# Group 1 of the second feed-forward prepared in the last score slots, and the silu table loaded ahead of the join

## The chip, the cores and the metric

The kernel runs on the 8 cores of one Trainium2 chip. Each core computes 256 of the 2 x 1024 tokens; there is no traffic between cores. The time is that of the slowest core, in device microseconds. Engines: PE (matrix products), ACT (activations and copies), DVE and POOL (element by element), SP (here only issues DMA transfers).

## The reference

A layer of three residual blocks, D = 512, H = 2048:

```
x = x + 0.5 * ffn(layernorm(x))
x = x + mix(layernorm(x) * gamma + beta)
x = x + 0.5 * ffn(layernorm(x))

ffn(x) = fwht(silu(x @ W1.T) * (x @ W3.T)) @ W2.T       # fwht: Walsh-Hadamard transform of length H
mix: w = sigmoid((xn @ Wx) @ Ww + bw), k = xn @ Wk, v = xn @ Wv, r = sigmoid(xn @ Wr)
     state = (1 - w_t) * state + k_t v_t^T ; y_t = r_t @ state ; out = y @ Wout
```

## The kernel before

**Precision by splitting.** Products are made from two rounded parts of each operand. A weight block arrives by DMA in float32 (`raw`), ACT copies it into the rounding type (`hi`), and DVE or POOL subtracts (`lo = raw - hi`). PE then issues three matmuls where one would do: hi x hi, hi x lo, lo x hi.

**Groups.** The hidden dimension of a feed-forward is cut into NG = 8 groups of 256. A group g has three parts m: the up weights W1 (m = 0) and W3 (m = 1), and the down weights W2 (m = 2, already transformed by the Hadamard matrix, `w2p`). In the second feed-forward (`second_feed_forward`) the raw parts lie in `group_raw(g % 2)`, and the split parts of even groups in `wb` (`wb0`), those of odd groups in `ffn_wb` (`wb1`). For group g, PE runs `up(n, 0)`, `up(n, 1)` with n = g (for each half h = 0, 1: 12 matmuls into the bank `ffn_gate`, then 12 into `ffn_lin`) and `downs(n - 1)` (12 matmuls of 512 columns). Group 0's ups are different (`up_first`): they take the raw float32 weights from the space `early` as they are, in plain float32 passes, and so need no split.

**Who prepares what.** `high_part(g, m)` on ACT makes the hi part; POOL makes the lo parts for m = 0 and 1, and DVE `down_low(g)` for m = 2. Between those, each of ACT and DVE handles the hidden tile (n, h): ACT silu from `ffn_gate`, DVE product with `ffn_lin`, ACT hi part, DVE lo part (`ffn_hid_lo`). Each engine takes its instructions in the written order; semaphores hold it where data or a free place is missing. SP issues the loads of group g when `down_low(g - 2)` is done (`down_lo`) and, for g > 2, when POOL has finished the ups of group g - 2 (`up_lo`).

**Around the join.** The mixing block ends in numbered slots s = 0 to END - 1 = 26. In each, PE interleaves a score level (while there are any) with a projection (`FILL[s]`), ACT and DVE take what it leaves. The last slots hold projections of `v` and products of keys and values. Behind them come the state outputs, the output projection, the residual, the layer norm of the two own token tiles and their transposes; ACT copies these into `first_xt` (plain) and `xt` (hi). Then the second feed-forward starts with `up_first`. SP loads group 0's ups into `early[:, 4]` as soon as the last decay projection (slot 21) is done, and group 1's three parts into `group_raw(1)` when both key-value sums are done (`state_done`). Group 1's hi and lo parts are made in the second feed-forward, like those of the others. The silu of hidden tile (0, 0) is the first use of that function since the sigmoids of the mixing, so ACT loads a table ahead of it.

Of the kernel before, what the change touches and what calls it, by code (L numbers as in the profile page):

```python
# [20 lines left out]
ALU = mybir.AluOpType  # L21
ACT = mybir.ActivationFunctionType
# [830 lines left out]
def second_feed_forward(nc, block, signals, sh, mix, w1g, w3g, w2p, raw_loaded, out):  # L853
# [9 lines left out]
    with ExitStack() as ctx:  # L863
# [36 lines left out]
        added = sem("added")  # L900
        stored = sem("stored")

        PARTS = [(g, m) for g in range(NG) for m in range(3)][2:]


        LAST = [(t, slice(D // 2 * i, D // 2 * (i + 1)), (down, gate)[i][t]) for t in range(tiles) for i in range(2)]
# [3 lines left out]
            return PARTS.index((g, m)) + 1  # L910

        def ups_lo(g, m):
            return 2 * g + m + 1 - 2

        @block.sync
        def _(sp):
            for g in range(2, NG):

                sp.wait_ge(up_lo, ups_lo(g - 2, 1)) if g > 2 else None
                sp.wait_ge(down_lo, g - 1)  # L920
                for m in range(3):
                    sp.dma_start(raw[g % 2][m], (w1g, w3g, w2p)[m][g]).then_inc(raw_loaded[m][g % 2], 16)
            for i, (t, cols, psum) in enumerate(LAST):
                sp.wait_ge(added, (NG - 1) * tiles + i + 1)
                sp.dma_start(out[:, t, cols], sh.x[:, t, cols]).then_inc(stored, 16)
            sp.wait_ge(stored, 16 * len(LAST))

        @block.gpsimd
        def _(pool):
            for g in range(1, NG):  # L930
                for m in range(2):

                    pool.wait_ge(weights_hi, parts_hi(g, m))
                    nc.gpsimd.tensor_tensor(w_lo[g % 2][m], raw[g % 2][m], w_hi[g % 2][m],  # L934
                                            ALU.subtract).then_inc(up_lo, 1)

        @block.tensor
        def _(pe):
            def up(n, h):
                cols = slice(h * P, (h + 1) * P)  # L940
                for m, (psum, done, used) in enumerate(((gate[h], gate_done, silu_done), (lin[h], lin_done, hid_done))):
                    hi, lo = w_hi[n % 2][m], w_lo[n % 2][m]
                    if h == 0:
                        pe.wait_ge(up_lo, ups_lo(n, m))
                    pe.wait_ge(used, HT * n + h - 1)
                    for k in range(KD):
                        nc.tensor.matmul(psum[:, 0:width], hi[:, k, cols], xt_hi[:, k, :], start=(k == 0), stop=False)  # L947
                        nc.tensor.matmul(psum[:, 0:width], hi[:, k, cols], xt_lo[:, k, :], start=False, stop=False)  # L948
                        last = nc.tensor.matmul(psum[:, 0:width], lo[:, k, cols], xt_hi[:, k, :],
                                                start=False, stop=(k == KD - 1))  # L950
                    last.then_inc(done, 1)
# [64 lines left out]

            up_first()
            pe.wait_ge(*mix["xt"])
            for n in range(NG):
                if n:  # L1020
                    up(n, 0)
                    up(n, 1)
                if n:
                    downs(n - 1)
            last_downs()

        @block.scalar
        def _(act):
            def hidden_tile(n, h):
                act.wait_ge(gate_done, HT * n + h + 1)  # L1030
                if n:

                    act.wait_ge(hid_done, HT * n + h - 1)
                nc.scalar.activation(silu[:, h, :], gate[h][:, 0:width], ACT.Silu).then_inc(silu_done, 1)
                act.wait_ge(hid_done, HT * n + h + 1)
                if n >= 2:

                    act.wait_ge(down_done, tiles * n - tiles)
                nc.scalar.activation(hid_hi[:, n % 2, h, :], hid[:, h, :], ACT.Copy).then_inc(hi_done, 1)

            def high_part(g, m):
                b = g % 2
                if g >= 2:

                    if m < 2:
                        act.wait_ge(lin_done, HT * (g - 1))
                    else:
                        act.wait_ge(down_done, tiles * (g - 1))

                act.wait_ge(raw_loaded[m][b], 16 * (g // 2 + 1) - (16 if b == 0 and m < 2 else 0))  # L1050
                nc.scalar.activation(w_hi[b][m], raw[b][m], ACT.Copy).then_inc(weights_hi, 1)  # L1051

            act.wait_ge(*mix["out"])
            high_part(0, 2)
            for n in range(NG):
                g = n + 1
                for h in range(HT):
                    if g < NG and (h == 0 or n):
                        high_part(g, h)
                    if h == 0 and n == 0:  # L1060
                        high_part(g, 1)
                    hidden_tile(n, h)
                if g < NG:
                    high_part(g, 2)
# [40 lines left out]
                nc.vector.tensor_tensor(xt, xt, psum[:, cols], ALU.add).then_inc(added, 1)  # L1105


def mixing(nc, block, signals, sh, ffn1, w1g, w3g, w2p, next_loaded, wo_in, masks_in, in_history_in, early, mix_split):

# [39 lines left out]
    with ExitStack() as ctx:  # L1151
# [3 lines left out]
        def sem(name):  # L1155
            return signals.enter_context(nc.semaphore(f"mix_{name}"))
# [9 lines left out]
        kh = [kh_space[:, HIST * (1 - i):HIST * (2 - i)] for i in range(2)]  # L1166

        first_ups = [early[:, 4, 2 * D * m:2 * D * (m + 1)].rearrange("p (k c) -> p k c", c=GH) for m in range(2)]
        first_xt = early[:, 5, 0:2 * D].rearrange("p (k t) -> p k t", t=OWN)

        ktok_space = sh.x[:, OT:, :].rearrange("p n d -> p (n d)")
        ktok = [ktok_space[:, HIST * p:HIST * (p + 1)] for p in range(NPAIR)]
# [56 lines left out]
        next_xn_ready = sem("next_xn_ready")  # L1229
        next_transposed = sem("next_transposed")  # L1230
        next_copied = sem("next_copied")
        next_hi_ready = sem("next_hi_ready")
        next_xt_ready = sem("next_xt_ready")

# [12 lines left out]
        @block.sync  # L1247
        def _(sp):
            sp.wait_ge(*ffn1["mix_lo"])
            sp.dma_start(wo_raw, wo_in).then_inc(wo_loaded, 16)  # L1250
            sp.wait_ge(*ffn1["down"])
            sp.dma_start(masks[:, :, :], masks_in).then_inc(masks_loaded, 16)
            sp.dma_start(in_history[:, :], in_history_in).then_inc(history_loaded, 16)

            sp.wait_ge(proj_done, use_of["decay", NPAIR - 1, 1] + 1)
            for m, src in enumerate((w1g, w3g)):
                sp.dma_start(first_ups[m], src[0]).then_inc(group_loaded[m], 16)

            sp.wait_ge(kt_done, 2 * NPAIR)
            sp.dma_start(sh.group_raw(0)[2], w2p[0]).then_inc(next_loaded[2][0], 16)  # L1260

            sp.wait_ge(state_done, U)
            for m in range(3):
                sp.dma_start(sh.group_raw(1)[m], (w1g, w3g, w2p)[m][1]).then_inc(next_loaded[m][1], 16)

        @block.gpsimd
        def _(pool):
# [205 lines left out]
        def _(act):  # L1473
# [71 lines left out]
            for s in range(max(SLOTS, END)):  # L1545
                u, l = divmod(s, L)
                if s < SLOTS and l >= ON_DVE:
                    keep_scores(u, l)
                if s < END:
                    if FILL[s][0] == "v":  # L1550
                        v_tile(FILL[s][1])
                    else:
                        projected(FILL[s])
                for t in T_AT.get(s, ()):
                    z_tile(t)
                if s == AT["own", 1, 2]:

                    act.wait_ge(wo_loaded, 16)
                    act.wait_ge(proj_done, use_of["own", 1, 0] + 1)
                    nc.scalar.activation(w_hi[WO], wo_raw, ACT.Copy).then_inc(wo_hi_ready, 1)  # L1560
                if s in KT_AT:
                    key_tokens(*KT_AT[s])
            for u in range(U):

                act.wait_ge(state_done, u + 1)
                nc.scalar.activation(state[:, 2 * u:2 * u + 2, :], sum_banks[u][:, 0:P], ACT.Copy).then_inc(state_ready, 1)
            for u in range(U):
                y_high(u)
            for j in range(OT):
                act.wait_ge(next_transposed, j + 1)  # L1570
                nc.scalar.activation(first_xt[:, :, j * P:(j + 1) * P], row[j][:, :].rearrange("p (k t) -> p k t", k=KD),
# [4 lines left out]
        def _(dve):  # L1576
# [101 lines left out]
            for s in range(max(SLOTS, END)):  # L1678
# [8 lines left out]
                if s < END:  # L1687
# [3 lines left out]
                        key_scaled(FILL[s])  # L1691
                    if FILL[s][0] == "v" and OT <= FILL[s][1] < OT + NPAIR:
                        scan(FILL[s][1] - OT)
            for u in range(U):
                dve.wait_ge(yhi_ready, u + 1)
                hi, lo = (part[:, 2 * u:2 * u + 2, :] for part in yt)
# [27 lines left out]
            for j in range(OT):  # L1724
                next_low(j)
    return {"xt": (next_xt_ready, OT), "first_ups": (first_ups, first_xt, next_copied), "first_loaded": group_loaded,
            "second_row": (row[1], next_xn_ready, next_transposed), "out": (out_done, OT), "residual": (res_done, OT)}


def build(nc, x, in_history, w1g, w3g, w2t, wxt, ww, wk, wv, wr, wo, bw, gamma, beta, had, ident, masks, out):  # L1730
# [5 lines left out]
    with ExitStack() as ctx:  # L1736
# [6 lines left out]
        block = ctx.enter_context(nc.Block())  # L1743
        ffn1 = first_feed_forward(nc, block, ctx, sh, x, w1g, w3g, w2t, wxt, ww, had, ident, gamma, beta, bw, w2p, wxw,
                           (wr_v, wk_v, wxw, wv_v), early, mix_w, mix_split)
        mix = mixing(nc, block, ctx, sh, ffn1, w1g, w3g, w2p, raw_loaded, wo_v, masks, in_history, early, mix_split)
        second_feed_forward(nc, block, ctx, sh, mix, w1g, w3g, w2p, raw_loaded, out.rearrange("(n p) d -> p n d", p=P))


# [51 lines left out]
```

## Time and profile before

| | |
|---|---|
| median of 3 runs | 488.15 us (488.07 to 488.15) |
| the profiled execution: its time, its span | 488.04 us, 486.3 us (core 5, the slowest) |
| spans of the 8 cores | 484.0 to 486.3 us |
| PE busy | 473.9 us (97% of the span), 2578 matmuls |
| DVE, ACT, POOL busy | 292.6, 163.8, 95.8 us |
| second feed-forward, from its first matmul | from 411.72 us on |

The span runs from the first to the last instruction of core 5; the execution's own time is 1.7 us longer. PE's share includes stretches in which matmuls are issued more slowly than they could be, so the places where it waits are read from the waits and the timeline.

### The profile page before, as it was taken

Reading aid. Unit: us, or ns where it says so; the run is one execution under the profiler, and the core shown is the slowest. Engines: PE = TensorE matmul, PEld = TensorE weight load, DVE = VectorE, ACT = ScalarE, POOL = GpSimd, SP = SyncE. Lnnn points to the kernel's source line nnn. Section 1 sums busy time; section 2 is a strip of 40 time slices with the busy share of each in tenths; the row PEclk is TensorE's granted clock in tenths of the full one; section 3 lists DMA queues with packets and bytes.
Section 4 is the critical chain, followed back from the end, with each engine's and each line's share of the span. In section 5 each row is a group of like instructions: output and inputs, shape, how many; then the busy total and the mean of one; then the engine's idle time right before and its main releaser. Section 6 shows DMA issues by size and latency. Waiting matters only on the chain.

```text
span 486.3 us, 6495 instructions; the slowest of 8 cores (484.0 to 486.3 us)
## 1 busy us (share of the span) xinstructions
PE 473.9 (97%) x2578; PEld 399.2 (82%) x2578; DVE 292.6 (60%) x450; ACT 163.8 (34%) x255; POOL 95.8 (20%) x41
## 2 busy tenths in 40 slices
PE   5999999999999999999999999999999999899997
PEld 1478888888888888888888889988898887899997
DVE  2489897897552433443353689976584206588664
ACT  0273354336602230221222413433223121655441
POOL 0000000003700312070325523000000000366740
PEclk9899999999999999999999999999999999999999
DMA  8996035442480112020062021000000223458621
GB/s 232 288 296 189 1 84 154 101 138 66 151 261 0 43 44 86 1 86 1 4 168 88 1 86 61 1 2 0 1 0 1 88 50 126 116 149 255 198 64 43
DMA packets 27725, 45.30 MB, mean 93 GB/s; under 512 B 1584, under 2 KB 16688, under 8 KB 27440
## 3 DMA queue, kind: packets, MB, share of 16 engines
q1 hardware_dynamic: 27696, 44.90, 31.4%
q8 instruction: 20, 0.33, 0.3%
q14 instruction: 9, 0.07, 0.1%
HBM read 39.13 MB, written 5.77 MB: 92 GB/s over the span
## 4 chain that ended last, share of the span: by engine, by line
PE 92%; DVE 3%; ACT 2%; POOL 1%; issue 1%; DMA 1%; SPq 0%; DVEq 0%; ACTq 0%
PE mix_pj L1277 9%; PE ffn_gate L483 6%; PE ffn_down L518 6%; PE ffn_lin L483 6%; PE ffn_gate L481 6%; PE ffn_gate L482 6%; PE ffn_lin L482 6%; PE ffn_down L517 6%; PE ffn_down L516 6%; PE ffn_lin L481 6%; PE mix_row L1277 5%; PE ffn_down L457 4%; PE mix_lv L1353 3%; POOL ffn_wb L934 1%; PE ffn_lin L947 1%; PE ffn_lin L948 1%
## 5 line engine op out<-in xcount | busy, mean ns | idle before, releaser
L719 DVE TENSOR_TENSOR x<-x,ffn_down 128x512 f32<-128x512 f32 x64 | 43.4, 687 | 28.2 <-PE ffn_down L518 28.2
L700 DVE TENSOR_TENSOR ffn_hid<-ffn_silu,ffn_lin 128x512 f32<-128x512 f32 x32 | 22.0, 687 | 60.4 <-PE ffn_lin L483 54.1
L1277 PE MATMUL mix_pj<-xt,mix_w 128*128 128x256 f32 (+1 forms) x336 | 55.4, 318 | 0.0
L1277 PEld LDWEIGHTS mix_pj<-xt,mix_w 128*128 128x128 f32 x336 | 47.0, 189 | 3.9
L934 POOL TENSOR_TENSOR ffn_wb<-raw,ffn_wb 128x1024 fp32r<-128x1024 f32 x8 | 19.9, 2498 | 125.9 <-ACT ffn_wb L1051 125.9
L679 DVE TENSOR_TENSOR early<-early 128x1024 f32<-128x1024 f32 x32 | 38.7, 1221 | 0.5
L582 ACT ACTIVATE ffn_silu<-ffn_gate 128x512 f32<-128x512 f32 x32 | 19.0, 594 | 54.2 <-PE ffn_gate L483 54.2
L430 POOL TENSOR_TENSOR wb<-raw,wb 128x1024 fp32r<-128x1024 f32 x4 | 11.1, 2807 | 127.1 <-ACT wb L562 127.1
L481 PE MATMUL ffn_gate<-xt,wb 128*128 128x512 f32 x64 | 25.3, 395 | 0.0
L457 PE MATMUL ffn_down<-early 128*128 128x512 f32 x32 | 18.6, 740 | 6.9 <-DMA early<-in_ww 4.8
L481 PE MATMUL ffn_gate<-xt,ffn_wb 128*128 128x512 f32 x64 | 25.0, 391 | 0.0
L483 PE MATMUL ffn_gate<-xt,ffn_wb 128*128 128x512 f32 x64 | 24.9, 389 | 0.0
L482 PE MATMUL ffn_gate<-xt,wb 128*128 128x512 f32 x64 | 24.9, 389 | 0.0
L483 PE MATMUL ffn_lin<-xt,ffn_wb 128*128 128x512 f32 x64 | 24.9, 389 | 0.0
L483 PE MATMUL ffn_gate<-xt,wb 128*128 128x512 f32 x64 | 24.9, 389 | 0.0
L481 PE MATMUL ffn_lin<-xt,wb 128*128 128x512 f32 x64 | 24.9, 389 | 0.0
L482 PE MATMUL ffn_lin<-xt,wb 128*128 128x512 f32 x64 | 24.9, 389 | 0.0
L483 PE MATMUL ffn_lin<-xt,wb 128*128 128x512 f32 x64 | 24.9, 389 | 0.0
L481 PE MATMUL ffn_lin<-xt,ffn_wb 128*128 128x512 f32 x64 | 24.9, 389 | 0.0
L482 PE MATMUL ffn_lin<-xt,ffn_wb 128*128 128x512 f32 x64 | 24.9, 389 | 0.0
L482 PE MATMUL ffn_gate<-xt,ffn_wb 128*128 128x512 f32 x64 | 24.9, 389 | 0.0
L1277 PE MATMUL mix_row<-mix_w,xt 128*128 128x512 f32 x96 | 24.1, 400 | 0.0
(225 smaller groups left out, 1161.9 us busy)
## 6 DMA issues: line engine op xcount, KB each, us to landing
raw<-in_w1g SPq DMA_DIRECT2D x15, 512.0 KB, 5.5
raw<-in_w3g SPq DMA_DIRECT2D x15, 512.0 KB, 6.9
raw<-w2p SPq DMA_DIRECT2D x14, 512.0 KB, 5.8
early<-in_w2t SPq DMA_DIRECT2D x4, 1024.0 KB, 10.8
w2p<-ffn_wb_f SPq DMA_DIRECT2D x8, 384.0 KB, 5.9
early<-in_wxt SPq DMA_DIRECT2D x4, 256.0 KB, 6.6
early<-in_ww SPq DMA_DIRECT2D x4, 256.0 KB, 7.2
x<-in_x SPq DMA_DIRECT2D x4, 256.0 KB, 6.4
```

The source lines that it names most:

```text
L457: last = nc.tensor.matmul(down[m][:, :], wx_sb[:, k, m * P:(m + 1) * P], ww_sb[:, k, :], start=(k == 0), stop=(k == KD - 1))
L481: nc.tensor.matmul(psum[:, :], hi[:, k, cols], xt_hi[c][:, k, :], start=(k == 0), stop=False)
L482: nc.tensor.matmul(psum[:, :], hi[:, k, cols], xt_lo[c][:, k, :], start=False, stop=False)
L483: last = nc.tensor.matmul(psum[:, :], lo[:, k, cols], xt_hi[c][:, k, :], start=False, stop=(k == KD - 1))
L516: nc.tensor.matmul(down[t][:, :], hh[:, h, cols], hi[:, h, :], start=(h == 0), stop=False)
L517: nc.tensor.matmul(down[t][:, :], hh[:, h, cols], lo[:, h, :], start=False, stop=False)
L518: last = nc.tensor.matmul(down[t][:, :], hl[:, h, cols], hi[:, h, :], start=False, stop=(h == HT - 1))
L679: nc.vector.tensor_tensor(dst[:, :, i], src[:, :, 0], src[:, :, 1], (ALU.add, ALU.subtract)[i]).then_inc(flown, 1)
L700: nc.vector.tensor_tensor(hid[:, h, :], silu[:, h, :], lin[h][:, :], ALU.mult).then_inc(hid_done, 1)
L719: nc.vector.tensor_tensor(xt, xt, down[t][:, :], ALU.add).then_inc(added, 1)
L934: nc.gpsimd.tensor_tensor(w_lo[g % 2][m], raw[g % 2][m], w_hi[g % 2][m], ALU.subtract).then_inc(up_lo, 1)
L1277: last = nc.tensor.matmul(psum, lhs[a][:, kk, lcols], rhs[e][:, kk, rcols], start=(i == 0), stop=(i == len(steps) - 1))
```

## The change

Four edits belong together.

1. **Group 1's ups are loaded earlier and elsewhere.** SP issues them directly behind group 0's ups, into `early[:, 5]` (`second_ups`), where Wx and Ww lay at the start of the program. Behind `state_done` only group 1's down part is loaded. `first_xt`, which lay in `early[:, 5]`, moves to `sh.x[:, OT:OT + 2]`, the place of the key tokens.
2. **They are split in the mixing.** In slot END - 2 ACT makes both hi parts into `mix_w[:, WK]` (`second_split`), the place of the key weights; DVE makes both lo parts behind its last slot. POOL makes none for group 1 any more, ACT two fewer in the second feed-forward.
3. **The silu table is loaded ahead**, by a silu of 4 columns into `pad`, which ACT runs after the last `y_high` and before the transposes of the next block.
4. **Waits.** PE waits once for `second_lo` behind `up_first`; `up(1, .)` takes `second_split` and does not wait for POOL. SP waits for `up_lo` only from g = 4 on, since `raw` of group 1's ups is not in use: the loads of group 3 wait for `down_low(1)` alone.

The diff, without its numbering of parts:

```
         @block.sync
             for g in range(2, NG):
-                sp.wait_ge(up_lo, ups_lo(g - 2, 1)) if g > 2 else None
+                if g > 3:
+                    sp.wait_ge(up_lo, ups_lo(g - 2, 1))
                 sp.wait_ge(down_lo, g - 1)
...
         @block.gpsimd
-            for g in range(1, NG):
+            for g in range(2, NG):
                 for m in range(2):
                     pool.wait_ge(weights_hi, parts_hi(g, m))
...
             def up(n, h):
-                    hi, lo = w_hi[n % 2][m], w_lo[n % 2][m]
-                    if h == 0:
+                    hi, lo = mix["second_split"][m] if n == 1 else (w_hi[n % 2][m], w_lo[n % 2][m])
+                    if h == 0 and n > 1:
                         pe.wait_ge(up_lo, ups_lo(n, m))
...
             up_first()
             pe.wait_ge(*mix["xt"])
+            pe.wait_ge(mix["second_lo"], 2)
...
             for n in range(NG):
                 g = n + 1
                 for h in range(HT):
-                    if g < NG and (h == 0 or n):
+                    if 2 <= g < NG:
                         high_part(g, h)
-                    if h == 0 and n == 0:
-                        high_part(g, 1)
                     hidden_tile(n, h)
...
-        first_xt = early[:, 5, 0:2 * D].rearrange("p (k t) -> p k t", t=OWN)
+        first_xt = sh.x[:, OT:OT + 2, :].rearrange("p n d -> p (n d)").rearrange("p (k t) -> p k t", t=OWN)
+        second_ups = [early[:, 5, 2 * D * m:2 * D * (m + 1)].rearrange("p (k c) -> p k c", c=GH) for m in range(2)]
+        second_split = [[mix_w[:, WK, i].rearrange("p k d -> p (k d)")[:, 2 * D * m:2 * D * (m + 1)].rearrange(
+            "p (k c) -> p k c", c=GH) for i in range(2)] for m in range(2)]
...
+            for m, src in enumerate((w1g, w3g)):
+                sp.dma_start(second_ups[m], src[1]).then_inc(second_loaded[m], 16)
...
             sp.wait_ge(state_done, U)
-            for m in range(3):
-                sp.dma_start(sh.group_raw(1)[m], (w1g, w3g, w2p)[m][1]).then_inc(next_loaded[m][1], 16)
+            sp.dma_start(sh.group_raw(1)[2], w2p[1]).then_inc(next_loaded[2][1], 16)
...
+                if s == END - 2:
+                    for m in range(2):
+                        act.wait_ge(second_loaded[m], 16)
+                        nc.scalar.activation(second_split[m][0], second_ups[m], ACT.Copy).then_inc(second_hi, 1)
...
             for u in range(U):
                 y_high(u)
+            nc.scalar.activation(sh.pad[:, 0:KD], neg_bw[:, :], ACT.Silu).then_inc(silu_table, 1)
...
+            for m in range(2):
+                dve.wait_ge(second_hi, m + 1)
+                nc.vector.tensor_tensor(second_split[m][1], second_ups[m], second_split[m][0],
+                                        ALU.subtract).then_inc(second_lo, 1)
```

How it moves ACT's instructions, from the last slots of the mixing to the first groups of the feed-forward. Before, with `raw<-mix_row` the v projections, `x<-mix_kt` the key tokens, `wb<-mix_lv` `y_high`, and L1051 `high_part`:

```order
L1483 ACTIVATE raw<-mix_row 128x512
L1566 ACTIVATE mix_state<-mix_state_sum 128x128
L1566 ACTIVATE mix_state<-mix_kt 128x128
L1537 ACTIVATE wb<-mix_lv 128x512 x2
L1571 ACTIVATE early<-mix_row 128x4x128
L184 ACTIVATE xt<-mix_row 128x4x128
L1571 ACTIVATE early<-mix_row 128x4x128
L184 ACTIVATE xt<-mix_row 128x4x128
L1027 UNCONDITIONAL_BRANCH
L1051 ACTIVATE wb<-raw 128x1024
L1051 ACTIVATE ffn_wb<-raw 128x1024 x2
L1034 ACT_TABLE_LOAD
```

And of the change, first the last slots of the mixing:

```order
L1544 ACTIVATE x<-mix_kt 128x512
L1494 ACTIVATE raw<-mix_row 128x512
L1544 ACTIVATE x<-mix_kt 128x256
L1577 ACTIVATE mix_w<-early 128x1024 x2
L1494 ACTIVATE raw<-mix_row 128x512
L1581 ACTIVATE mix_state<-mix_state_sum 128x128
```

then from `y_high` to the first silu of the feed-forward:

```order
L1548 ACTIVATE wb<-mix_lv 128x512 x2
L1585 ACT_TABLE_LOAD
L1585 ACTIVATE pad<-mix_neg_bw 128x4
L1588 ACTIVATE x<-mix_row 128x4x128
L184 ACTIVATE xt<-mix_row 128x4x128
L1588 ACTIVATE x<-mix_row 128x4x128
L184 ACTIVATE xt<-mix_row 128x4x128
L1030 UNCONDITIONAL_BRANCH
L1054 ACTIVATE wb<-raw 128x1024
L1037 ACTIVATE ffn_silu<-ffn_gate 128x256
```

Two copies and the table load have left the place between `high_part(0, 2)` and the first silu; they stand before the last v projection and behind `y_high`.

SP's transfers before, from the loads of group 0's ups to those of group 2:

```order
L1257 DMA early<-in_w1g 128x1024
L1257 DMA early<-in_w3g 128x1024
L1260 DMA raw<-w2p 128x1024
L1264 DMA raw<-in_w1g 128x1024
L1264 DMA raw<-in_w3g 128x1024
L1264 DMA raw<-w2p 128x1024
```

And of the change:

```order
L1267 DMA early<-in_w1g 128x1024
L1267 DMA early<-in_w3g 128x1024
L1269 DMA early<-in_w1g 128x1024
L1269 DMA early<-in_w3g 128x1024
L1272 DMA raw<-w2p 128x1024
L1275 DMA raw<-w2p 128x1024
```

The number of transfers is the same; two of them have moved ahead of group 0's down part. Of POOL's 14 subtractions in the second feed-forward the first two are gone. PE's matmuls and their order are unchanged.

## Rows read from the trace of the kernel before

**Rows 1.** The page, part 4: shares of the chain that ended last, by engine.
```profile
PE 92%; DVE 3%; ACT 2%; POOL 1%; issue 1%; DMA 1%; SPq 0%; DVEq 0%; ACTq 0%
```

**Rows 2.** Waits of PE on core 5, 372 to 487 us: total, times, longest.
```profile
PE ffn_gate L947 <- ACT ffn_silu L1034: 1.3, 1, 1.3
PE ffn_lin L947 <- POOL ffn_wb L934: 0.5, 1, 0.5
```

**Rows 3.** Timeline of ACT, core 5: start, duration (us), engine, line, operation [idle before].
```profile
417.03 2.01 ACT L1051 ACTIVATE ffn_wb<-raw 128x1024 fp32r<-128x1024 f32 x2
419.06 1.28 ACT L1034 ACT_TABLE_LOAD   x1
420.35 0.39 ACT L1034 ACTIVATE ffn_silu<-ffn_gate 128x256 f32<-128x256 f32 x1
...
424.95 1.04 ACT L1051 ACTIVATE wb<-raw 128x1024 fp32r<-128x1024 f32 x1
...
427.07 1.05 ACT L1051 ACTIVATE wb<-raw 128x1024 fp32r<-128x1024 f32 x1
```

**Rows 4.** Timeline of PE, core 5, 418 to 440 us.
```profile
418.55 1.06 PE L1012 MATMUL ffn_lin<-early 128*128 128x128 f32 x8
...
427.27 0.39 PE L965 MATMUL ffn_down<-wb,ffn_hid_hi 128*128 128x512 f32 x1
...
430.01 0.28 PE L947 MATMUL ffn_gate<-xt,wb 128*128 128x256 f32 x1
...
431.42 0.28 PE L947 MATMUL ffn_lin<-xt,wb 128*128 128x256 f32 x1
...
440.03 0.39 PE L947 MATMUL ffn_lin<-xt,ffn_wb 128*128 128x256 f32 x1
```

**Rows 5.** Timeline of POOL, core 5, 415 to 440 us.
```profile
418.17 4.84 POOL L934 TENSOR_TENSOR ffn_wb<-raw,ffn_wb 128x1024 fp32r<-128x1024 f32 x2 [116.32 <-ACT ffn_wb L1051]
426.06 5.04 POOL L934 TENSOR_TENSOR wb<-raw,wb 128x1024 fp32r<-128x1024 f32 x2 [3.05 <-ACT wb L1051]
432.29 2.39 POOL L934 TENSOR_TENSOR ffn_wb<-raw,ffn_wb 128x1024 fp32r<-128x1024 f32 x1 [1.19 <-ACT ffn_wb L1051]
437.57 2.40 POOL L934 TENSOR_TENSOR ffn_wb<-raw,ffn_wb 128x1024 fp32r<-128x1024 f32 x1 [2.89 <-ACT ffn_wb L1051]
```

**Rows 6.** Timeline of POOL on core 3, the same stage.
```profile
432.41 5.92 POOL L934 TENSOR_TENSOR ffn_wb<-raw,ffn_wb 128x1024 fp32r<-128x1024 f32 x2 [1.48 <-ACT ffn_wb L1051]
```

**Rows 7.** Timeline of DVE, core 5.
```profile
417.25 1.23 DVE L1089 TENSOR_TENSOR wb<-raw,wb 128x1024 fp32r<-128x1024 f32 x1 [0.32 <-ACT wb L1051]
...
432.51 3.25 DVE L1089 TENSOR_TENSOR wb<-raw,wb 128x1024 fp32r<-128x1024 f32 x1
```

**Rows 8.** Timeline of SP's DMA queue, core 5.
```profile
418.50 0.33 SPq L922 DMA_DIRECT2D raw<-in_w1g  x1
418.87 0.43 SPq L922 DMA_DIRECT2D raw<-in_w3g  x1
...
436.68 0.43 SPq L922 DMA_DIRECT2D raw<-w2p  x1
442.67 0.33 SPq L922 DMA_DIRECT2D raw<-in_w1g  x1
```

**Rows 9.** DMA issues, 418 to 426 us: KB, us from issue to landing.
```profile
raw<-in_w1g SPq DMA_DIRECT2D x1, 512.0 KB, 4.9
raw<-in_w3g SPq DMA_DIRECT2D x1, 512.0 KB, 6.8
```

**Rows 10.** DMA issues, 435 to 442 us.
```profile
raw<-w2p SPq DMA_DIRECT2D x1, 512.0 KB, 7.1
```

**Rows 11.** Timeline of ACT, core 5, end of the mixing.
```profile
397.38 0.60 ACT L1483 ACTIVATE raw<-mix_row 128x512 f32<-128x512 f32 x1 [2.12 <-PE mix_row L1277]
...
410.98 0.60 ACT L1571 ACTIVATE early<-mix_row 128x512 f32<-128x512 f32 x1 [7.22 <-PE mix_row L1428]
```

**Rows 12.** Timeline of DVE, core 5, end of the mixing.
```profile
401.05 0.69 DVE L1697 TENSOR_TENSOR wb<-mix_lv,wb 128x512 fp32r<-128x512 f32 x1 [10.25 <-ACT wb L1537]
```

More of the change, by code:

```diff
@@ L901, in second_feed_forward @@
         stored = sem("stored")
-        PARTS = [(g, m) for g in range(NG) for m in range(3)][2:]
+        PARTS = [(g, m) for g in range(NG) for m in range(3) if g >= 2 or m == 2]
         LAST = [(t, slice(D // 2 * i, D // 2 * (i + 1)), (down, gate)[i][t]) for t in range(tiles) for i in range(2)]
@@ L912, in ups_lo @@
         def ups_lo(g, m):
-            return 2 * g + m + 1 - 2
+            return 2 * (g - 2) + m + 1
         @block.sync
@@ L1048, in high_part @@
                         act.wait_ge(down_done, tiles * (g - 1))
-                act.wait_ge(raw_loaded[m][b], 16 * (g // 2 + 1) - (16 if b == 0 and m < 2 else 0))
+                act.wait_ge(raw_loaded[m][b], 16 * (g // 2 + (m == 2)))
                 nc.scalar.activation(w_hi[b][m], raw[b][m], ACT.Copy).then_inc(weights_hi, 1)
@@ L1105, in _, with mixing @@
                 nc.vector.tensor_tensor(xt, xt, psum[:, cols], ALU.add).then_inc(added, 1)
-def mixing(nc, block, signals, sh, ffn1, w1g, w3g, w2p, next_loaded, wo_in, masks_in, in_history_in, early, mix_split):
+def mixing(nc, block, signals, sh, ffn1, w1g, w3g, w2p, next_loaded, wo_in, masks_in, in_history_in, early, mix_w, mix_split):
     U = NPAIR // 2
@@ L1231, in mixing @@
         next_copied = sem("next_copied")
+        second_loaded = [sem(f"second_loaded{m}") for m in range(2)]
+        second_hi = sem("second_hi")
+        second_lo = sem("second_lo")
+        silu_table = sem("silu_table")
         next_hi_ready = sem("next_hi_ready")
@@ L1726, in mixing @@
     return {"xt": (next_xt_ready, OT), "first_ups": (first_ups, first_xt, next_copied), "first_loaded": group_loaded,
+            "second_split": second_split, "second_lo": second_lo,
             "second_row": (row[1], next_xn_ready, next_transposed), "out": (out_done, OT), "residual": (res_done, OT)}
@@ L1745, in build @@
                            (wr_v, wk_v, wxw, wv_v), early, mix_w, mix_split)
-        mix = mixing(nc, block, ctx, sh, ffn1, w1g, w3g, w2p, raw_loaded, wo_v, masks, in_history, early, mix_split)
+        mix = mixing(nc, block, ctx, sh, ffn1, w1g, w3g, w2p, raw_loaded, wo_v, masks, in_history, early, mix_w, mix_split)
         second_feed_forward(nc, block, ctx, sh, mix, w1g, w3g, w2p, raw_loaded, out.rearrange("(n p) d -> p n d", p=P))
```

## The prediction

> **What bounds the kernel now.** I read first the chain that ended last: PE holds 92% of it [rows 1]. So only places count where PE stands still, and the change touches one stage, the start of the second feed-forward. Next come PE's waits in that stage, where the reader is to see two: 1.3 us in front of the gate matmuls of `up(1, 0)`, ended by ACT's first silu, and 0.5 us in front of its lin matmuls, ended by POOL [rows 2]. The timelines then say what was late. On ACT, two hi copies of group 1 stand from 417.03 to 419.04, the table load from 419.06 to 420.34, the silu from 420.35 to 420.74 [rows 3]; PE's last plain matmul was issued by then, its group of eight beginning at 418.55 and ending at 419.61 [rows 4]. On POOL the two lo parts of group 1 end at 418.17 + 4.84 = 423.01 [rows 5].
>
> Behind these, I look for what is nearly late, since a PE that starts sooner meets it. POOL's lo parts of group 2 end at 426.06 + 5.04 = 431.10; PE takes the second of them at 431.42, 0.3 us later [rows 4, 5]. For group 3, the second lo part ends at 437.57 + 2.40 = 439.97 and PE's lin group starts at 440.03 [rows 4, 5]. A lin group follows its gate group by 431.42 - 430.01 = 1.41 us, and a `downs` takes 430.01 - 427.27 = 2.74 [rows 4]; so PE would have been ready for `up(3, 0)`'s lin at 431.42 + 3 x 1.41 + 2.74 + 1.41 = 439.8. That is a third, hidden stall of 0.2 us. The preparation chain of groups 2 and 3 runs level with PE, and this decides the prediction.
>
> **The change, part by part.**
>
> *What leaves the path at the join.* Without the copies and the table load the first silu can run at 417.03, a moment after its gate bank (the group in front of 418.55's is done, since the table load hid that). Its hidden product waits for DVE's `down_low(0)`, which ends at 417.25 + 1.23 = 418.48 [rows 7]. PE reaches `up(1, 0)` at about 419.5 and needs the silu for the gate and the product for lin, 1.4 us later; both are there. POOL has no part in it. So `up(1, 0)` starts at 419.5 without a stall.
>
> One term is weighed against the notes. The row shows the silu table at 1.28 us, and 420.35 - 419.04 = 1.31 us between the neighbours on ACT [rows 3]. The Trainium skill, ScalarE: Activation LUTs, section What ACT_TABLE_LOAD costs, puts a switch of sets at 1.28 us for the load and 1.38 us for a drain. By that figure the estimate of what leaves ACT's path would be 2.66 us instead of 1.3; the trace has room for the load alone. Either way the sum below stays, as ACT is then no longer what PE waits for.
>
> *What is added in the mixing.* ACT's two copies go in front of the last v projection's copy at 397.38, ahead of which ACT idles 2.12 us [rows 11]; two such copies take 2.01 [rows 3]. They fit with 0.1 us over. DVE's two lo parts, 1.23 us each by the nearest row, go into an idle time of 10.25 us [rows 7, 12]. If the copies slipped by 0.3 us, the last v tile would be late by 0.2 for the key-value sums behind it, and PE with it; the bounds are 0 and 0.3, and I take 0. The table load and the small silu, at most 1.28 + 0.39, go into 7.22 us of idle ACT ahead of 410.98 [rows 3, 11]. SP's two added loads are two that it had before; they come 18 us sooner, in slots where PE moves on the data of SBUF alone. All this is hidden. If the cover of the DMA were gone, ACT would wait in slot 25 with the v tile behind it.
>
> *Group 2: what is late next.* SP loads it when `down_low(0)` is done, at 418.50 as before, since nothing in front of that moves. The first part lands at 418.50 + 4.9 = 423.40, the second at 418.87 + 6.8 = 425.67 [rows 8, 9]. Before, ACT came to them only at 424.95 and 427.07 [rows 3], being late with group 1. Now it copies the first at about 423.5. POOL began 426.06 - 424.95 = 1.11 us behind that copy's start, so it begins at 424.6. The second copy, from 425.75 to 426.8, is ready before POOL is free. The pair took 5.04 us [rows 5] and ends at 429.65. PE, from 419.5 with 4 x 1.41 for `up(1, .)` and 2.74 for `downs(0)`, starts `up(2, 0)` at 427.9 and wants its lin at 429.3. It waits 0.4 us and starts at 429.7 instead of 431.42: a gain of **1.7 us**. The two stalls removed are not all earned, because the landing of group 2 caps it.
>
> *Group 3: the second cap.* SP may now load it at the end of `down_low(1)`, near 422.85: with the hidden tiles (0, .) out of the way at about 420.5, one copy of 1.05 and the 1.23 of DVE. It lands behind group 2's transfers, so I give its first part from 4.9 to 6.8 us: 427.75 to 429.65 [rows 9]. ACT has the hidden tile (1, 1) and `high_part(2, 2)` first and is free near 429.2. POOL's first lo part of group 3 thus starts between 430.3 and 430.8. DVE, which came to `down_low(2)` at 432.51 or 1.41 us after POOL's pair of group 2 [rows 5, 7], comes at 431.06, while POOL is at work. There the row shows 3.25 us for an operation of 1.23: DVE stood until POOL's operation ended at 434.68. The next silu's product, ACT's copy behind it and POOL's second lo part all follow, so that this ends 437.57 + 2.40 - 432.29 = 7.68 us after the first one's start. That gives 437.98 to 438.48. PE wants it at 429.7 + 3 x 1.41 + 2.74 + 1.41 = 438.08. It starts between 438.08 and 438.55 instead of 440.03. The bounds are gains of 1.95 and 1.5. I take the lower, because the queue is busy with group 2 until then: **1.5 us**.
>
> *Groups 4 to 7.* They had no stall on core 5 [rows 2], and all their triggers (POOL, `down_low`, PE's `downs`) move with PE. I count them at nothing.
>
> *The sum.* 488.04 - 1.5 = 486.54 for an execution like the profiled one. The median of the runs lies 0.11 above it, 488.15, which gives 486.65; I say **486.6 us**.
>
> **The rivals.**
>
> *A, as above:* 1.2 to 1.95 us gained, 486.2 to 487.0. For it: both caps come from landings and from an order of instructions that the change leaves alone.
>
> *B, no cap bites.* Faster landings remove both stalls. PE would come to `up(3, 0)`'s lin at 419.5 + 8 x 1.41 + 2 x 2.74 + 1.41 = 437.7, a gain of 2.3: 485.8. Against it: the second part would have to land 0.4 us sooner on the slowest core of the eight.
>
> *C, the early load of group 3 holds up group 2.* It is issued at 422.85, when group 2's second part has 2.8 us to go. If they share the engines, the second part lands later, and each us costs one us at `up(2, 0)`'s lin beyond the first 0.2. A landing after 428 leaves no gain; at 429.5 the kernel is 1.5 us slower, 489.6. Against it: a load issued at 442.67 met a transfer issued at 436.68 that still took 7.1 us, to 443.78, no longer than its like [rows 8, 10]. The Trainium skill, DMA: Bandwidth & Descriptors, section Two DMAs through the same engine are not ordered, says that descriptors of a queue start in order but are pipelined. By this rule some overlap is possible, and the overlap in the trace was 1.1 us only.
>
> *D, POOL and DVE fall into the costly order more often.* When POOL's first lo part begins before `down_low`, the pair spans 7.68 us; on core 3, where DVE came first, it took 5.92 [rows 6]. The difference of 1.8 us is more than PE's slack. Were groups 4 to 7 hit on the slowest core, 0.2 to 1.0 us would come back: 486.8 to 487.6. The order hangs on tenths: 431.06 against 430.8 above. The Trainium skill, SBUF — State Buffer, section SBUF: two separate sides, has the rule: the port pair of GpSimd and a DVE operation with two SBUF inputs goes whole to whichever starts first. The trace agrees with its 3.25 us.
>
> *E, nothing changes.* The chain of groups 2 and 3 would have to stand where it was, for example if the loads landed as late as ACT used to come (1.5 us later): 488.1.
>
> **How the numbers follow.** A 0.62, B 0.10, C 0.10, D 0.14, E 0.04. A measurement of this kernel tells about 0.2%, or 1.0 us, from no change: faster means below 487.2. A and B lie there, of D 0.06: 0.78. C splits into 0.05 and 0.05, D leaves 0.07 within and 0.01 slower, E 0.04 within: 0.16 within, 0.06 slower. The range takes A, B's middle and most of D: 485.9 to 487.5.
>
> **What the profile will show.** PE without a wait at `up(1, 0)`, which starts near 419.5; one table load near 403.8; ACT's two copies between 395.2 and 397.3 and its v copy still at 397.4. The first copy of group 2 starts near 423.5, named as waiting for the DMA. PE waits up to 0.4 us for POOL at `up(2, 0)`'s lin (429.7) and again at `up(3, 0)`'s (438.1 to 438.6). If PE never waits there, B is right; if group 2's second part takes over 8 us to land, C; if PE's waits for POOL come in groups 4 and later, D. The forecast is wrong if the starting point of the feed-forward itself moves, which the mixing's slots would show.

## The result and the profile after

| | before | after |
|---|---|---|
| median (range) of 5 executions each, us | 488.15 (488.07 to 488.78) | 486.64 (485.88 to 486.78) |
| ratio, 95% interval | | 0.9962 (0.9943 to 0.998) |
| profiled execution: time, span | 488.04, 486.3 | 485.88, 484.1 (core 6) |
| spans of the 8 cores | 484.0 to 486.3 | 480.6 to 484.1 |
| POOL busy | 95.8 | 89.1 |

The kernel became 1.5 us faster. The forecast was 486.6, and the time is inside its range. That agreement hides two terms of the wrong size, as the sections below show. The rows here are those of core 6, the slowest after; it is set against core 5 of before by counting from t0, the start of PE's last group of plain matmuls: 418.55 before, 418.08 after. (In the experiments some executions had one die at a lower clock and are left out, so medians there stand on 1 to 8 executions; of e2's profile the cores of the undisturbed die are used.)

PE's waits on core 6, from 372 us to the end (total, times, longest), against [rows 2]:

```profile
PE mix_row L1439 <- DVE xn L167: 0.5, 1, 0.5
PE ffn_gate L1014 <- ACT x L1588: 0.3, 1, 0.3
PE ffn_lin L949 <- POOL wb L936: 0.2, 1, 0.2
```

Both waits of `up(1, 0)` are gone. The first two rows here belong to the layer norm and stood before too, with the same 0.5 and 0.3; the last is new, in front of `up(2, 0)`'s lin group. ACT's timeline, against [rows 3, 11]:

```profile
394.67 2.01 ACT L1577 ACTIVATE mix_w<-early 128x1024 fp32r<-128x1024 f32 x2
396.91 0.60 ACT L1494 ACTIVATE raw<-mix_row 128x512 f32<-128x512 f32 x1 [0.22 <-PE mix_row L1288]
...
403.30 1.28 ACT L1585 ACT_TABLE_LOAD   x1
404.59 0.21 ACT L1585 ACTIVATE pad<-mix_neg_bw 128x4 f32<-128x4 f32 x1
...
416.57 0.38 ACT L1037 ACTIVATE ffn_silu<-ffn_gate 128x256 f32<-128x256 f32 x1
...
423.00 1.06 ACT L1054 ACTIVATE wb<-raw 128x1024 fp32r<-128x1024 f32 x1 [1.94 <-DMA raw<-in_w1g]
...
425.14 1.05 ACT L1054 ACTIVATE wb<-raw 128x1024 fp32r<-128x1024 f32 x1
...
428.51 1.04 ACT L1054 ACTIVATE ffn_wb<-raw 128x1024 fp32r<-128x1024 f32 x1
```

The two copies of slot 25 end at 396.68 and the v copy follows 0.2 us later, on time: ACT waits for PE there, on all eight cores. The table load lies in the idle time behind `y_high`. The first silu starts 1.5 us ahead of t0 instead of 1.8 us behind it (420.35 - 418.55). The copies of group 2 start at 423.00 and 425.14. The first is now held by the DMA. Group 3's first copy follows at 428.51. PE, against [rows 4]:

```profile
418.89 0.36 PE L949 MATMUL ffn_gate<-xt,mix_w 128*128 128x256 f32 x1
...
427.35 0.28 PE L949 MATMUL ffn_gate<-xt,wb 128*128 128x256 f32 x1
...
429.15 0.39 PE L949 MATMUL ffn_lin<-xt,wb 128*128 128x256 f32 x1 [0.23 <-POOL wb L936]
```

`up(1, 0)` starts 0.81 us after t0, on all eight cores; this is the pitch of the plain matmuls and no wait. At `up(2, 0)` the lin group starts 1.80 us behind the gate group where 1.41 is the usual distance: 0.4 us lost. (The profile's 0.2 counts only from the modelled end of the matmul before it.) POOL, against [rows 5]:

```profile
424.14 4.96 POOL L936 TENSOR_TENSOR wb<-raw,wb 128x1024 fp32r<-128x1024 f32 x2 [122.64 <-ACT wb L1054]
429.63 2.40 POOL L936 TENSOR_TENSOR ffn_wb<-raw,ffn_wb 128x1024 fp32r<-128x1024 f32 x1 [0.54 <-ACT ffn_wb L1054]
434.93 2.41 POOL L936 TENSOR_TENSOR ffn_wb<-raw,ffn_wb 128x1024 fp32r<-128x1024 f32 x1 [2.89 <-ACT ffn_wb L1054]
438.37 2.40 POOL L936 TENSOR_TENSOR wb<-raw,wb 128x1024 fp32r<-128x1024 f32 x1 [1.03 <-ACT wb L1054]
443.66 2.40 POOL L936 TENSOR_TENSOR wb<-raw,wb 128x1024 fp32r<-128x1024 f32 x1 [2.89 <-ACT wb L1054]
```

Its first work of the stage is group 2. That pair ends at 424.14 + 4.96 = 429.10, and PE's lin group starts at 429.15. Then comes group 3, whose second operation ends at 437.34, and group 4, whose two operations are also 5.3 us apart. DVE's `down_low` says why, against [rows 7]:

```profile
430.50 2.62 DVE L1090 TENSOR_TENSOR wb<-raw,wb 128x1024 fp32r<-128x1024 f32 x1
...
438.74 3.11 DVE L1090 TENSOR_TENSOR ffn_wb<-raw,ffn_wb 128x1024 fp32r<-128x1024 f32 x1
```

Both take far more than 1.2 us: they began 0.9 and 0.4 us behind an operation of POOL and stood until that ended. Group 3 had this order before too; in group 4 it is new. Before, on core 5, DVE came to it 0.25 us ahead of POOL, and POOL's pair spanned 5.76 us instead of the 7.69 of now:

```profile
441.38 1.22 DVE L1089 TENSOR_TENSOR ffn_wb<-raw,ffn_wb 128x1024 fp32r<-128x1024 f32 x1
```

```profile
441.63 5.76 POOL L934 TENSOR_TENSOR wb<-raw,wb 128x1024 fp32r<-128x1024 f32 x2 [1.66 <-ACT wb L1051]
```

What this costs is seen on PE in groups 3 and 4:

```profile
437.50 0.28 PE L949 MATMUL ffn_lin<-xt,ffn_wb 128*128 128x256 f32 x1
...
444.51 0.28 PE L949 MATMUL ffn_gate<-xt,wb 128*128 128x256 f32 x1
...
446.12 0.39 PE L949 MATMUL ffn_lin<-xt,wb 128*128 128x256 f32 x1
```

`up(3, 0)`'s lin starts at 437.50, 0.16 us behind POOL's end and 1.41 behind its gate group: no wait. `up(4, 0)`'s starts at 446.12, just behind POOL's 443.66 + 2.40 = 446.06, and 1.61 instead of 1.41 us behind its gate group: a wait of 0.2. The loads of groups 2 and 3, first SP's issues, then the times to landing of group 2's ups, then of group 3's first part:

```profile
418.03 0.33 SPq L924 DMA_DIRECT2D raw<-in_w1g  x1
...
422.35 0.33 SPq L924 DMA_DIRECT2D raw<-in_w1g  x1
```

```profile
raw<-in_w1g SPq DMA_DIRECT2D x1, 512.0 KB, 4.9
raw<-in_w3g SPq DMA_DIRECT2D x1, 512.0 KB, 5.8
```

```profile
raw<-in_w1g SPq DMA_DIRECT2D x1, 512.0 KB, 5.5
```

Against [rows 9], the second part of group 2 landed in 5.8 us instead of 6.8, though group 3 was now issued behind it. On core 1 of the same execution the same two loads took longer, on core 0 they took less. Core 1, then the first part on core 0:

```profile
raw<-in_w1g SPq DMA_DIRECT2D x1, 512.0 KB, 5.4
raw<-in_w3g SPq DMA_DIRECT2D x1, 512.0 KB, 6.9
```

```profile
raw<-in_w1g SPq DMA_DIRECT2D x1, 512.0 KB, 3.3
```

This difference between cores decides which of them waits, and it follows an order. For the same execution, the issue of group 2's first part, its time to landing, and the end of PE's last matmul from t0, all in us:

| cores | issued | landed after | end |
|---|---|---|---|
| 0, 1 | 416.19, 417.03 | 3.3, 5.4 | 62.4, 63.8 |
| 2, 3 | 417.46, 416.24 | 4.7, 3.4 | 63.2, 62.5 |
| 4, 5 | 417.60, 415.45 | 5.0, 3.3 | 63.8, 62.5 |
| 6, 7 | 418.03, 415.93 | 4.9, 3.2 | 63.4, 62.4 |

In each pair of neighbouring cores the one that issues first has its load after 3.2 to 3.4 us and never waits; the one that issues 0.8 to 2.2 us later has it after 4.7 to 5.4 and waits. The kernel before shows the same split (3.1 to 3.3 and 4.5 to 5.1), and so does the repeat of the change (3.1 to 3.4 and 4.4 to 5.0). Where the later core was 3.4 us behind its neighbour (core 6 in e3's profile), its load took 3.6 us and it did not wait. That the two loads of a pair hinder each other while both are under way fits all this, but no run set the offset of the cores, so the cause stays argued. The cores that are behind anyway fall back further, and the slowest core is one of them.

The next table gives, for each profile, the least and the largest value over the cores: the starts of two lin groups, and the end of PE's last matmul, all in us from t0, read from the cores' PE timelines.

| profile | `up(2, 0)` lin | `up(3, 0)` lin | end |
|---|---|---|---|
| before | 12.86 to 12.88 | 21.25 to 21.53 | 64.7 to 65.7 |
| after | 10.50 to 11.52 | 18.87 to 19.87 | 62.4 to 63.8 |
| after, again | 10.50 to 11.18 | 18.87 to 19.71 | 62.4 to 63.6 |
| e1 table only | 13.06 to 13.21 | 21.43 to 21.58 | 64.9 to 65.1 |
| e2 no early table (cores 4 to 7) | 10.50 to 11.27 | 18.88 to 20.02 | 62.4 to 64.1 |
| e3 group 3 held | 10.50 to 11.37 | 18.88 to 21.42 | 62.4 to 65.4 |
| e4 third copy | 10.50 to 11.18 | 18.87 to 19.74 | 62.4 to 63.8 |
| e5 low parts first | 10.52 to 11.36 | 18.89 to 19.71 | 62.4 to 63.2 |
| e6 group 2 early | 10.50 to 10.69 | 18.87 to 19.06 | 62.4 to 62.6 |
| e7 groups 2 and 3 early | 10.51 to 10.69 | 18.88 to 19.06 | 62.4 to 62.6 |

In the after row, cores 0, 3, 5 and 7 never wait for a weight. Cores 1, 2, 4 and 6 wait at group 2 and again later. The time is that of the slowest core.

### The profile page after: what moved, and what is told of

Same layout as the page of the kernel before. It is cut to its first block, busy times and chain, and to the rows that moved or that the text cites. A ratio compares the mean times of both kernels' runs of the same rounds, so it can differ in the third digit from the quotient of the medians.

```text
span 484.1 us, 6494 instructions; the slowest of 8 cores (480.6 to 484.1 us)
## 1 busy us (share of the span) xinstructions
PE 474.0 (98%) x2578; PEld 398.8 (82%) x2578; DVE 296.9 (61%) x452; ACT 163.4 (34%) x256; POOL 89.1 (18%) x39
## 4 chain that ended last, share of the span: by engine, by line
PE 92%; DVE 2%; DMA 2%; ACT 1%; POOL 1%; issue 1%; SPq 0%; DVEq 0%; ACTq 0%
PE mix_pj L1288 9%; PE ffn_down L516 6%; PE ffn_gate L481 6%; PE ffn_lin L481 6%; PE ffn_down L517 6%; PE ffn_gate L482 6%; PE ffn_lin L482 6%; PE ffn_down L518 6%; PE ffn_gate L483 6%; PE ffn_lin L483 6%; PE mix_row L1288 5%; PE ffn_down L457 4%; PE mix_lv L1364 3%; PE ffn_lin L949 1%; PE ffn_lin L951 1%; PE ffn_lin L950 1%
## 5 line engine op out<-in xcount | busy, mean ns | idle before, releaser
L936 POOL TENSOR_TENSOR wb<-raw,wb 128x1024 fp32r<-128x1024 f32 x6 | 14.6, 2434 | 130.3 <-ACT wb L1054 130.3
L430 POOL TENSOR_TENSOR wb<-raw,wb 128x1024 fp32r<-128x1024 f32 x4 | 11.1, 2806 | 126.7 <-ACT wb L562 126.7
```

## The experiments

e1 to e4 shared the executions of the kernel before (median 488.55), e5 to e7 and the change again another set (488.63).

**e1: the table alone.** On the kernel before:

```
                 y_high(u)
+            nc.scalar.activation(sh.pad[:, 0:KD], neg_bw[:, :], ACT.Silu).then_inc(silu_table, 1)
```

> The kernel before with one edit of the change alone: the silu table loaded behind y_high by a silu of 4 columns. Theory A (the join is held by POOL and the preparation chain): the first silu moves 1.3 us forward and PE's 1.3 us wait for it goes, but POOL's lo part of group 1's W3 still ends 4.84 us after it began, so the lin matmuls of up(1, 0) start where they did, 4.5 us after the last plain group; the time stays at 488.1 (within 0.2 us). Theory B (the table load is on the path): 1.3 us faster, 486.8.

Measured: 487.98 and 488.21, where the kernel before ran in 487.80 to 489.25 beside it. Two executions say little; the profile says that the stage did not become shorter (64.9 to 65.1 us, before 64.7 to 65.7), as theory A had it. The waits of PE on its slowest core:

```profile
PE ffn_gate L947 <- POOL ffn_wb L934: 1.2, 1, 1.2
PE ffn_lin L947 <- POOL ffn_wb L934: 0.9, 1, 0.9
```

The first silu started 0.4 us behind t0 (419.20 on this core) instead of 1.8, but the wait at the gate group is 1.2 us instead of 1.3: its releaser is now POOL's first lo part. POOL had been only 0.1 us ahead of the silu that the profile named [rows 2]. In [rows 5] this can be read: half of 4.84 us behind 418.17 is 420.6, against the silu's end at 420.74. The lin group, expected where it was, came 0.2 us later (t0 + 4.73 instead of 4.52), as POOL's pair took 5.05 us here. So the table load by itself was worth nothing, and my text, which gave the wait of 1.3 us to ACT alone, read only the last of two releasers.

**e2: the change without the early table.** The silu of 4 columns is left out:

```
-            nc.scalar.activation(sh.pad[:, 0:KD], neg_bw[:, :], ACT.Silu).then_inc(silu_table, 1)
```

> The changed kernel without the early silu, so that the table is loaded in front of the first silu of the second feed-forward again. Theory A: silu (0, 0) comes 1.3 us later, near 1.0 us before PE asks for its bank; the product and the lo part of the hidden tile have some us until downs(0). PE starts up(1, 0) without a wait or with one under 0.3 us, and what follows is capped by group 2: same as the changed kernel within 0.3 us (486.6). Theory B: all of 1.3 us comes back, 487.9.

Measured: 486.59, ratio 0.996 (0.9945 to 0.9974): the change's own. On core 5 of its profile, ACT:

```profile
417.02 1.28 ACT L1037 ACT_TABLE_LOAD   x1
418.31 0.38 ACT L1037 ACTIVATE ffn_silu<-ffn_gate 128x256 f32<-128x256 f32 x1
```

The silu ends at 418.69, t0 + 0.3, before PE asks at t0 + 0.8. The starts of `up(1, 0)` are 0.81 on every core. This half of the change neither gains nor costs: with the two copies gone, there is room for the load.

**e3: the loads of group 3 held.** SP waits until POOL has made group 2's first lo part:

```
+                if g == 3:
+                    sp.wait_ge(up_lo, ups_lo(2, 0))
                 sp.wait_ge(down_lo, g - 1)
```

> The changed kernel with SP's loads of group 3 held until POOL has made the first lo part of group 2, about where they were issued before the change (4 us later than in the changed kernel). Theory A: group 3's first part lands 4 us later, POOL's first lo part of group 3 begins near 14.8 us after the last plain group instead of 11.6; DVE's down_low(2) then comes first, the pair runs in its short order (5.9 us instead of 7.7) and PE's lin of up(3, 0) waits at most 0.5 us: 486.6 to 487.1. Rival C (the early load of group 3 slows group 2's landing): group 2's second part lands 0.5 us or more sooner than in the changed kernel, the wait of up(2, 0)'s lin goes, and the time is 486.2 or less.

Measured: 487.33, ratio 0.9975 (0.9963 to 0.9986), 0.7 us above e2 in the same set (the two intervals overlap a little). Rival C falls: with nothing of group 3 issued behind it, group 2's second part took 6.8 us on core 3, and the wait at `up(2, 0)`'s lin stayed (up to 11.37). The wait expected for group 3, at most 0.5 us, was too small. On core 3, in order of start, the issue, DVE's `down_low(2)` and ACT's first copy of group 3:

```profile
427.23 0.33 SPq L926 DMA_DIRECT2D raw<-in_w1g  x1
...
431.15 1.21 DVE L1092 TENSOR_TENSOR wb<-raw,wb 128x1024 fp32r<-128x1024 f32 x1
...
433.47 1.06 ACT L1056 ACTIVATE ffn_wb<-raw 128x1024 fp32r<-128x1024 f32 x1 [4.25 <-DMA raw<-in_w1g]
```

DVE did come first, and its 1.21 us is undisturbed. But ACT stood for the load until 433.47, 6.2 us behind the issue, and `up(3, 0)`'s lin started at t0 + 21.04 on that core, 1.1 us late (its gate group started at 18.51, itself 0.3 late). The hold was longer than before the change: the issue came 8.7 us behind t0, on core 5 of before 7.8. So the 0.7 us, out of the 2.0 that e2 gained in this set, overstates what the early issue is worth. It is a needed part of the change all the same: cores 3 and 5 of this profile end at 65.1 and 65.4, as all cores did before.

**e4: a third copy in slot 25.**

```
                         act.wait_ge(second_loaded[m], 16)
+                        if m == 0:
+                            nc.scalar.activation(second_split[1][1], second_ups[0], ACT.Copy).then_inc(second_hi, 1)
```

DVE's waits for `second_hi` count one copy more.

> The changed kernel with a third copy of 128 x 1024 on ACT in slot 25, ahead of the two; it writes a place that is overwritten later, so the result is the same. It prices the cover of the two copies. Theory A: they fit with 0.2 us to spare and the key-value sums have another 0.3 us; 0.95 us more puts 0.4 to 0.5 us on PE's path, 487.1. If the cover is wider than read (an idle ACT that the profile does not show as such), no change: 486.6; if the v copy is already what PE waits for, the full 0.95: 487.6.

Measured: one execution, 487.39, which alone would settle little; the profile does. First the change on core 6, then this kernel on core 7:

```profile
396.80 1.15 PE L1387 MATMUL mix_kt<-raw,x 128*64 128x64 f32 x32
397.78 0.64 PE L1387 MATMUL mix_state_sum<-raw,x 128*64 128x64 f32 x16
```

```profile
397.37 1.15 PE L1387 MATMUL mix_kt<-raw,x 128*64 128x64 f32 x32
398.09 0.60 ACT L1494 ACTIVATE raw<-mix_row 128x512 f32<-128x512 f32 x1
...
398.83 0.69 PE L1387 MATMUL mix_state_sum<-raw,x 128*64 128x64 f32 x16 [0.31 <-ACT raw L1494]
```

The key-value sum behind the last v tile starts 0.98 us after the group ahead of it in the change, and 1.46 us here, because the v copy came at 398.09. The price is 0.48 us for 0.95 us of ACT, inside the 0.4 to 0.5 expected. The change's own two copies cost nothing, and a third would not be free.

**e5: DVE's low part ahead of its additions.** On the change:

```
+                if n + 1 < NG:
+                    down_low(n + 1)
                 if n:
                     for t in range(tiles):
                         add(n - 1, t)
-                if n + 1 < NG:
-                    down_low(n + 1)
```

> The changed kernel with DVE's down_low(n + 1) ahead of its two additions of downs(n - 1), in every group. Theory D (part of the gain is given back in groups 4 to 7, because POOL's first lo part begins just before down_low and the pair then spans 7.7 us): DVE comes 1.2 us sooner, ahead of POOL, the pair takes 5.9 us everywhere, and PE has no wait behind up(2, 0). The slowest cores go from 63.8 to about 63.0, the time falls by 0.4 to 0.8 us: 486.0. If the landing of the loads alone is what returns part of the gain, nothing changes: 486.6.

Measured: 485.92, ratio 0.9942 (0.9918 to 0.9966); the change again beside it 486.40, ratio 0.9959 (0.9942 to 0.9976). The intervals overlap, so the times alone do not order the two. The profiles do. DVE and POOL in group 3, on core 2, the slowest by its span:

```profile
429.77 1.21 DVE L1090 TENSOR_TENSOR wb<-raw,wb 128x1024 fp32r<-128x1024 f32 x1
...
430.07 3.17 POOL L936 TENSOR_TENSOR ffn_wb<-raw,ffn_wb 128x1024 fp32r<-128x1024 f32 x1 [0.51 <-ACT ffn_wb L1054]
...
433.99 2.39 POOL L936 TENSOR_TENSOR ffn_wb<-raw,ffn_wb 128x1024 fp32r<-128x1024 f32 x1 [0.74 <-ACT ffn_wb L1054]
```

DVE is at `down_low(2)` 0.3 us before POOL begins and takes 1.21 us; POOL's operation takes 3.17 instead of 2.40, and its second one follows 3.9 us after the first instead of 5.3. From `up(3, 0)`'s lin to the end all eight cores now take 43.49 us (for core 2, 63.07 - 19.58). In the change, core 6 took 63.41 - 19.42 = 43.99. So rival D's mechanism was at work in groups 4 to 7 on the slow cores, and cost 0.5 us above the 43.49 of the cores that never wait. The wait in front of group 2 stays, up to 11.36.

**e6: group 2's ups loaded at the end of the mixing.** On the change:

```
             sp.dma_start(sh.group_raw(1)[2], w2p[1]).then_inc(next_loaded[2][1], 16)
+            sp.wait_ge(y_done, U)
+            for m, src in enumerate((w1g, w3g)):
+                sp.dma_start(sh.group_raw(0)[m], src[2]).then_inc(next_loaded[m][0], 16)
...
-                for m in range(3):
+                for m in range(2 if g == 2 else 0, 3):
```

> The changed kernel with the up loads of group 2 issued at the end of the mixing, when both own outputs are done (the places are free since then), and only its down part behind down_low(0). Theory A (the landing of group 2 is the cap): ACT copies group 2 right behind group 1's down part, POOL is done with the pair some 2 us before PE asks, the wait of 0.2 to 1.0 us at up(2, 0)'s lin is gone on all cores. With group 3 loading alone, its parts land sooner too. The slowest core takes 62.4 to 63.0 us: time 485.6 to 486.0. If POOL's own pace is the cap, the wait stays: 486.6.

Measured: 485.59, ratio 0.9947 (0.993 to 0.9965). POOL and the waits of PE on core 2:

```profile
422.61 5.03 POOL L936 TENSOR_TENSOR wb<-raw,wb 128x1024 fp32r<-128x1024 f32 x2 [120.58 <-ACT wb L1054]
429.97 5.09 POOL L936 TENSOR_TENSOR ffn_wb<-raw,ffn_wb 128x1024 fp32r<-128x1024 f32 x2 [2.33 <-ACT ffn_wb L1054]
```

```profile
PE mix_row L1442 <- DVE xn L167: 0.5, 1, 0.5
PE ffn_gate L1014 <- ACT x L1591: 0.3, 1, 0.3
```

POOL has finished group 2 at 422.61 + 5.03 = 427.64, as `up(2, 0)` begins (t0 + 9.09 is 427.68) and 1.5 us before its lin. Group 3's pair takes 5.09 us, in the short order: DVE's `down_low(2)` began at 429.05, 0.9 us ahead of POOL. No core waits for a weight any more, and all take 62.4 to 62.6 us. The landing of group 2 was the cap, and with it the costly order went too, though DVE's code is the change's.

**e7: group 3's ups as well.**

```
+            for g in (2, 3):
+                for m, src in enumerate((w1g, w3g)):
+                    sp.dma_start(sh.group_raw(g % 2)[m], src[g]).then_inc(next_loaded[m][g % 2], 16)
...
-                for m in range(3):
+                for m in range(2 if g < 4 else 0, 3):
```

> As the run before, with the up loads of group 3 at the end of the mixing as well. Theory A: no load is waited for until group 4, all cores take 62.36 to 62.54 us from the last plain group, the floor of PE: time 485.3. Rival: POOL starts earlier, meets DVE's lo parts of the first hidden tiles and holds them as it did before the change, so that downs(0) waits: 486 or more.

Measured: 485.45, ratio 0.9938 (0.9919 to 0.9958), and the same 62.4 to 62.6 us on every core. It adds nothing to e6 that can be measured; nothing was left to add in this stage.

## Why the prediction came out right, and which of its steps did not

- **The join** (PE at `up(1, 0)` at 419.5, t0 + 0.95): measured t0 + 0.81. The place was right; the reading of the first wait was incomplete, as e1 showed that POOL alone would have held PE for all but 0.1 us of it.
- **The additions to the mixing, at nothing:** right. ACT's v copy is on time, DVE's two lo parts take 2.36 us and leave it 2.4 us idle, and e4 gives the price beyond the cover.
- **The table term:** in e2 the silu starts at 418.31, 1.29 us behind the start of the load; that this does not change the sum was right, as e1 and e2 show from both sides. The Trainium skill, ScalarE: Activation LUTs, section What ACT_TABLE_LOAD costs, adds a drain of 1.38 us to the load of 1.28; in these rows there is no room for it, so the trace decides against it here.
- **Group 2, a gain of 1.7 us at its lin:** measured 12.87 - 11.07 = 1.80, with the wait of 0.4 us that was expected. That it is the landing which caps the gain, and not POOL's pace, is shown by e6. It is the landing of the first part: ACT copied it at 423.00, as it landed, while the second had landed at 424.2 and was copied at 425.14. Rival B names the second part as the one that would have to come sooner, against the working itself.
- **Group 3, 1.5 us:** mis-sized. Measured 21.48 - 19.42 = 2.06 us, above even the upper bound of 1.95, and the wait foretold for `up(3, 0)`'s lin did not come. The term assumed a landing of 6.8 us behind the issue; it was 5.5, so ACT was held by its own order and POOL began at t0 + 11.55 instead of 12.25. The 7.68 us of the pair was right (7.71), and 437.34 was in time for PE.
- **Groups 4 to 7, counted at nothing:** this step failed. Not all triggers moved with PE. Counted from t0, `up(3, 0)`'s lin came 2.06 us sooner and DVE's `down_low(3)` 2.17 (22.83 to 20.66), but POOL's first lo part of group 4 came 2.79 sooner (23.08 to 20.29), because ACT's copy ahead of it had stood 0.85 us for the DMA before and does so no more. POOL thus got ahead of DVE and the pair fell into the long order. On core 6, PE took 43.99 us from `up(3, 0)`'s lin to its end, on core 5 of before 65.12 - 21.48 = 43.64: 0.35 us given back. Its place was in rival D, whose mechanism e5 confirms; D's price of 0.2 to 1.0 us held it. By its own sign, PE's waits for POOL in groups 4 and later, D came true beside A, where the two had been given as alternatives.
- **The sum.** 2.06 - 0.35 = 1.71 us for the stage, where 1.5 was written. The profiled execution gained 2.16, since core 6 came to t0 0.47 us sooner than core 5 of before. The median gained 1.51. That it met 1.5 so closely is luck: two errors that partly cancel, and the scatter of when the slowest core starts the stage (the largest t0 of the eight cores lies between 418.1 and 418.8 in the profiles of the change, e3 and e5 to e7). Measured a second time, beside e5 to e7, the change gained 488.63 - 486.40 = 2.23.
- **Rivals.** B (no cap bites) is what four of the eight cores did, but the time belongs to the others; e6 is B on all of them. C fell with e3. D is spoken of above. E did not happen.
- **The cores.** The working took one core as all. The landings of the same load took 3.2 to 5.4 us (first part) on the cores of one execution after the change, and this decided which of them end late. Core 5 of before, with its 4.9, happened to be the later one of its pair, so it stood for the right cores.

## What to carry to other kernels

When a stall is removed, look at what was ready just behind its releaser, and then at the next stages' margins: the gain ends where the first of them reaches zero, here the landing of the next group's weights. On eight cores look at the landings of all of them, and take the margin against the slowest. A load can go out as soon as its place is free, not only when the program's loop comes to it: e6 uses raw places that had been free at that point before the change too, and reaches PE's floor in this stage with a few more lines.

## What the runs showed of the hardware

- DVE and POOL exclude each other for whole operations, in both directions, where DVE subtracts two SBUF tiles: its operation took 3.11 us behind POOL instead of 1.2, and POOL's took 3.17 instead of 2.40 behind DVE (e5). DVE's product with `ffn_lin`, which lies in PSUM, was not held: it took 0.42 us at 424.37 on core 6, begun 0.2 us behind an operation of POOL. The Trainium skill, SBUF — State Buffer, section SBUF: two separate sides, says that the port pair goes whole to whichever of the two starts first and the other is blocked; these rows agree with it. Unexpected was how far the order reaches: POOL 0.4 us ahead gave a pair of 7.7 us (group 4 after the change), DVE 0.3 us ahead one of 6.3 (e5) and 0.9 us ahead one of 5.1 (e6).
- Of two neighbouring cores that issue the same 512 KB load 0.6 to 2.5 us apart, the first had it after 3.1 to 3.4 us and the second after 4.4 to 5.4, in the change and its repeat; at 3.4 us apart the second had it after 3.6 (e3). What they share is not shown.
- PE's pitch is not constant at a granted clock of 1.00. A group of 12 matmuls mostly takes 1.41 us, but at times 1.36 for a few groups: on core 6 behind the wait at 429.15 (430.63, 431.99, 433.35), and on core 0 in `up(1, .)`, with no wait ahead (t0 + 2.27, 3.63, 4.99, 6.35, where core 6 has 2.31, 3.72, 5.13, 6.55). This is why the cores that never wait end at 62.36 or at 62.54. Little of a wait comes back by it: the first group behind the wait took 1.48, so that the three took 4.20 instead of 4.23. Why there are two values is open.
